# Four scalings of the attention output in one go on GpSimd, instead of one after each of four masks

**Profiler page.** The page is one execution under the profiler, slowest core; times in us unless marked ns, Lnnn a source line. Parts: engine busy times, 40 slices in busy tenths (PEclk is TensorE's granted clock), DMA queues, the critical chain, the costliest instruction groups (busy, mean ns, idle before and its releaser), DMA issues. The chain is left out here.

```text
span 1234.4 us, 24467 instructions
## 1 busy us (share of the span) xinstructions
PE 1108.5 (90%) x9243; PEld 690.1 (56%) x9258; DVE 792.1 (64%) x2213; ACT 573.2 (46%) x1193; POOL 351.8 (29%) x416
## 2 busy tenths in 40 slices
PE   5789899878999889999999999999999979985898
PEld 3447644456765444455666545456777645662465
DVE  6833487657588444476888667674354576879855
ACT  3759334663425334364444355434543134548443
POOL 2445303100002300023554412216777123532000
PEclk9879999998999989999999999999999999997999
DMA  9000000000041030000000000235666400000001
GB/s 375 37 1 3 1 1 2 1 1 1 1 167 57 2 137 1 0 1 2 2 3 2 2 2 2 91 145 187 190 194 183 137 1 1 3 2 0 1 1 35
DMA packets 23491, 60.85 MB, mean 49 GB/s; under 512 B 3681, under 2 KB 12009, under 8 KB 22480
## 3 DMA queue, kind: packets, MB, share of 16 engines
q1 hardware_dynamic: 18864, 48.92, 11.3%
q0 software_dynamic: 4512, 10.37, 2.7%
HBM read 52.95 MB, written 8.29 MB: 50 GB/s over the span
## 5 line engine op out<-in xcount | busy, mean ns | idle before, releaser
L860 ACT ACTIVATE PT<-PS 128x384 f32<-128x384 f32 (+1 forms) x320 | 153.2, 531 | 185.8 <-PE PS L673 138.3
L793 DVE CUSTOM_DVE_ANT_0 junk<-PS,TRI 128x128 bf16<-128x128 f32 (+1 forms) x384 | 112.7, 353 | 3.9 <-PE PS L654 0.2
L269 PE MATMUL PS<-identb 128*128 128x512 bf16 x420 | 103.7, 386 | 6.4 <-PEq L626 1.8
L911 POOL TENSOR_TENSOR OD<-OD 128x256 f32<-128x256 f32 x24 | 17.4, 725 | 271.3 <-DVE OD L832 271.3
L654 PE MATMUL PS<-KS,QM 32*128 32x128 f32 (+1 forms) x768 | 86.8, 347 | 7.5 <-DVE QM L827 6.6
L901 POOL TENSOR_SCALAR_AFFINE_SELECT PT<-PT 128x512 f32<-128x512 f32 x96 | 60.9, 634 | 102.8 <-ACT PT L860 102.8
L832 DVE RECIPROCAL OD<-OD 128x256 f32<-128x256 f32 x40 | 69.9, 1747 | 30.9 <-ACT OD L868 25.9
L673 PE MATMUL PS<-QM,KS 32*128 32x256 f32 (+1 forms) x768 | 88.5, 348 | 0.0
L654 PEld LDWEIGHTS PS<-KS,QM 32*128 32x128 f32 x768 | 65.6, 184 | 30.2 <-DVE QM L827 16.6
L742 PE MATMUL PS<-PT,CST 128*32 128x256 f32 (+1 forms) x1280 | 75.4, 353 | 0.0
L1148 POOL TENSOR_TENSOR ROT<-RC,RS 128x512 f32<-128x512 f32 x16 | 20.3, 1270 | 176.2 <-DVE RS L1137 174.9
(11 more groups left out here) (374 smaller groups left out, 2610.9 us busy)
## 6 DMA issues: line engine op xcount, KB each, us to landing
WD<-w2d_in SPq DMA_DIRECT2D x47, 256.0 KB, 2.9
WU<-w2u_in SPq DMA_DIRECT2D x1, 5632.0 KB, 17.4
WA<-wl_in SPq DMA_DIRECT2D x1, 5137.0 KB, 16.1
GB<-gate_rows SPq DMA_DIRECT2D x8, 512.0 KB, 8.0
WU<-chosen SPq DMA_DIRECT2D x16, 256.0 KB, 5.4
WB<-wb_in SPq DMA_DIRECT2D x1, 3208.0 KB, 18.8
WA<-wa_in SPq DMA_DIRECT2D x1, 2560.0 KB, 15.9
WA<-w2s_in SPq DMA_DIRECT2D x6, 384.0 KB, 16.9
```

What stands on the lines that cost most here:

```text
L269: pe.matmul(PS[:, bank, :].rearrange("p (a n) -> p a n", a=4), identb[:], identb[:].rearrange("p (a n) -> p a n", a=1).to_broadcast([P, 4, ...
L793: last = dve.tensor_tensor_reduce(junk[:, s, m * P:m * T + P], PS[:, s, m * T:m * T + (m + 1) * P], TRI[:, (1 - m) * P:T], 1.0, NEG, ALU.a ...
L860: act.activation(PT[:, g % 3, st_slot(k), 0:W], PS[:, st_bank(g, k), 0:W], ACT.Exp, scale=scale).then_inc(S["at_exp"], 1)
```

**Timings so far.**

| | us |
|---|---|
| median of 3 runs | 1236.14 (1236.13 to 1236.3) |
| the profiled execution | 1236.14 |
| its span, first to last instruction | 1234.4 |
| PE busy in the span | 1108.5 (90%) |
| DVE busy | 792.1 (64%) |
| ACT busy | 573.2 (46%) |
| POOL busy | 351.8 (29%) |
| the 32 masks, L548, each | 0.633 |
| the 16 scalings, L543, each | 0.729 |

**Task.**

```python
q, k = rope(x @ wq), rope(x @ wk)
s = softcap * tanh((q @ k.T) * scale / softcap)
s = where(causal, s, -inf)
p = softmax(s)            # exp(s) / sum(exp(s)); the kernel divides after p @ v
x = x + (p @ v) @ wo
```

**Modification.** GpSimd's part of the attention is rewritten. Before, it scaled one unit of the batch behind after each of the pairs 2, 3, 4 and 5 of a batch (p % 8), each behind that pair's mask. After, it scales all four units behind the mask of pair 2, and the masks of pairs 3, 4 and 5 come behind all four. For the last batch the four scalings come at the end in both. The instructions, their operands and their waits are the same.

```diff
                 @block.gpsimd
                 def _(pool):
-                    def scaled(g):
-                        b, u = quad(g)
-                        pool.wait_ge(S["cap_wide"], d["cap_wide"] + g + 1)
-                        pool.wait_ge(S["cap_copied"], d["cap_copied"] + g + 1)
-                        o = QT[:, u, b * T:(b + 1) * T]
-                        pool.tensor_tensor(o, o, RB[:, u, :], ALU.mult).then_inc(S["cap_scaled"], 1)
+                    def scaled(b):
+                        for u in range(UNITS):
+                            g = b * UNITS + u
+                            pool.wait_ge(S["cap_wide"], d["cap_wide"] + g + 1)
+                            pool.wait_ge(S["cap_copied"], d["cap_copied"] + g + 1)
+                            o = QT[:, u, b * T:(b + 1) * T]
+                            pool.tensor_tensor(o, o, RB[:, u, :], ALU.mult).then_inc(S["cap_scaled"], 1)
 
                     for p in range(NPAIR):
                         pool.wait_ge(S["cap_exp"], d["cap_exp"] + p + 1)
                         v = PT[:, p % 6].rearrange("p h (a n) -> p (h a) n", a=4)[:, 0:8:2, :]
                         pool.affine_select(v, v, [[0, 4], [1, P]], ALU.is_ge, 0.0, base=0,
                                            channel_multiplier=-1).then_inc(S["cap_masked"], 1)
-                        if p >= 8 and 2 <= p % 8 < 2 + UNITS:
-                            scaled(UNITS * (p // 8 - 1) + p % 8 - 2)
-                    for u in range(UNITS):
-                        scaled(UNITS * (B - 1) + u)
+                        if p % 8 == 2 and p >= 8:
+                            scaled(p // 8 - 1)
+                    scaled(B - 1)
```

**After the run.** Slower: a run takes 0.60% more time than it did.

| | kernel before | changed kernel |
|---|---|---|
| median, us | 1236.14 (1233.16 to 1236.3, 4 runs) | 1242.26 (1238.07 to 1245.52, 4 runs) |
| ratio to before, 95% interval | | 1.0060 (1.0032 to 1.0089) |
| span of the profiled execution, us | 1234.4 | 1239.3 |
| mean granted clock of TensorE in it | 0.967 | 0.963 |

The change makes the kernel slower. The ratio times 1236.14 is 7.4 us, with 4.0 to 11.0 us as its interval; the forecast was 4.9 us. Three more runs of the changed kernel are on record, 1242.95, 1243.25 and 1246.23 us; the median of all seven is 1243.25. The two profiled spans differ by 4.9 us too, but that is a coincidence, as the table further down shows.

A forecast was written before the change was run, and what follows sets the result against it. TensorE and ScalarE together were taken to bound the attention stage. Delayed masks cost 1.1 + 1.9 + 1.9 = 4.9 us over three groups, giving 1241.0 us, range 1239.2 to 1242.8 us.

The forecast's parts named there:

- Which wait arises: TensorE, three times in the stage: three more scalings (2.08 us) before a mask with 0.17 us to spare; product about 1.9 us later.
- What of the waits reaches the end: Attention stage: about 1.1 us remain in the first group after ScalarE's slack, the whole 1.9 us in second and third.
- The sum: Three groups of the stage: 1.1 + 1.9 + 1.9 = 4.9 us, with all later stages starting that much later.
- a lower clock after the standstills: TensorE, after standing still three times: a lower clock would add to the sum; no size given.
- The way to no change: TensorE regains some 0.5 us in each of several rounds, leaving under 2 us, 1238.0 us; no change had chance 0.09.
- Nothing waits for the scalings that now come earlier: GpSimd in the attention stage: no work waits for the scalings moved earlier; no size given.

**Why the prediction was too low.**

The kernel became slower because TensorE, which limits this attention stage together with ScalarE, waits three times (once in each of the batches 1 to 3, the three groups) for a mask of GpSimd that now comes behind four scalings instead of one, and because TensorE's granted clock then drops to 0.50 for a stretch behind each wait. In the profiles the first costs 5.0 us and the second 4.6, together the 9.56 us by which the stage grew, from 39.28 to 48.84; it is measured from the last product ahead of the first late mask to the start of the last output projections. The ratios of two comparisons, 1.0060 (1.0032 to 1.0089) and 1.0079 (1.0053 to 1.0104), give 7.4 and 9.7 us. The forecast was 1241.0 us, 4.9 us more, with a range up to 1242.8. The median of the changed runs, 1242.26, lies just inside it, but 1.0060 times the 1236.14 us of before is 1243.6.

- **Which wait arises: right.** The prediction said that three more scalings ahead of one mask, 2.08 us, meet a slack of 0.17 us and make a product start 1.9 us late in each of three groups. The waits in the trace were 1.88, 2.14 and 1.88 us.
- **What of the waits reaches the end: right.** It gave 1.1 us for the first group, where ScalarE has slack, and 1.9 for each of the others. With TensorE kept busy by small matmuls during the waits, which leaves the masks just as late but the clock at 1.00, the groups cost 1.12, 1.89 and 1.97 us.
- **The sum: wrong, by a term that was left out.** The prediction named a lower clock after the standstills as something that "would add to the sum" and priced it at nothing. This is the step that failed. It cost 2.20 - 1.12 = 1.1, 3.78 - 1.89 = 1.9 and 3.58 - 1.97 = 1.6 us in the three groups, nearly as much again as the waits; in a second pair of profiles of these two kernels 1.4, 1.6 and 1.5. Of the 1.9 some 0.3 us are a longer wait, 2.14 us, behind scalings that started later. The price could be read in the trace of the kernel before: behind its last wait in this attention (2.87 us) the clock was 0.50 for 3.4 us, and 32 projection matmuls took 8.83 us, where two groups of 16 had taken 3.72 each at full clock, so about 1.4 us more. The first group pays less than the others: of its stretch, only about 2.5 us (3.0 in the second pair) lie ahead of the next tanh, worth half of that, and behind it TensorE runs ahead of ScalarE again.
- **The way to no change: wrong.** The prediction held it possible that TensorE regains 0.5 us in each of several rounds, which would leave under 2 us; the waits alone cost 5.0. TensorE does catch up with ScalarE in the first group, where that was in the sum. In the second the output projection follows the late product and ScalarE stands idle (2.64 us before, 6.48 after); in the third no scores are left, so there is nothing to run ahead of.
- **"Nothing waits for the scalings that now come earlier": right.** With the four scalings in a row one mask later, behind both masks of the quad, the stage took 39.29 us and the kernel's ratio was 1.0009 (0.9989 to 1.0029). Neither batching as such nor GpSimd's load costs anything here.

What stays open is when a wait brings the low clock. It did so behind all six waits of two profiles of the changed kernel. It did not in the one profile where only the third group was batched, behind a wait of the same 1.88 us, nor in the one profile with two scalings ahead of each late mask, behind three waits of 0.5 us; but five of that kernel's ten runs have a mean granted clock of 0.963 or 0.964, under every run of the kernel before on the same chip, so the short waits may bring low clock in some executions. Six cases out of six in two executions are also not six independent ones. What TensorE did just before is not all that decides: with the four scalings behind both masks of the quad the stage took 39.29 us against 39.28 before, at full clock and with the same 2.87 us wait at its end, and behind this wait the clock dropped in the kernel before (8.83 us for the projections) and stayed at 1.00 in the other (7.14). The execution's position against the clock's control may decide. The Trainium skill says of the clock ("TensorE: Matmul & The Clock Gate", Part 1) that the control runs freely and does not restart with the kernel, so that one kernel has different numbers of slow matmuls from run to run. The pieces outside the stage agree with that: with the same program ahead of the stage they took 95.98 to 100.25 us. The same wait of 2.87 us with and without a drop, four times each in eight profiles, fits it too, but no run here proves it.

Timing alone is weak on the size of the clock's part: on one chip the changed kernel and the one with filling differ by 2.2 us in the median, and their ratios 1.0079 and 1.0053 have overlapping intervals. The 4.6 us rest on the stage in two profiles of each, 48.84 and 48.73 against 44.26 and 44.22. The mean granted clock of every run, which does not tell where in the kernel it was low, points the same way beyond the profiled ones: 0.960 to 0.966 in all 13 runs of the changed kernel, 0.967 to 0.970 in all 19 with filling.

**What to carry to other kernels.**

Before moving work on a side engine, look at what sits right behind it in that engine's queue: here two masks belong to one product, extra work between them cost 5 us of waits, and the same work behind the pair cost nothing. When a change makes TensorE wait where its work sets the pace, put in the sum a term for work at half clock behind each wait, with a chance of its own, and widen the range upward by it; look in the trace of before for work behind a wait that ran at the lower clock, and take the price from there. Compare a stage between two marks in both traces, not only the spans: here the stage grew by 9.56 us while the two spans differed by 4.9.

**What the runs showed of the hardware.**

- A wait of TensorE of only 1.87 to 2.14 us, with dense work on both sides, was followed by granted clock 0.50 in six cases of six in the changed program; one of 1.88 us in another program was not. The low clock began between 1.0 us after the wait's end and, in one case, 0.2 us before it, and lasted 3.4 us. Fourteen bf16 matmuls of 256 columns (1.70 us) in that wait, leaving it idle for 0.26 us, kept the clock at 1.00 in six waits of six.
- At clock 0.50 the same group of row-sum matmuls took up to 1.53 us against 0.83, and the output projection that lay partly in such a stretch 4.80 us against 3.72.
- Behind one and the same wait of 2.87 us, the same 32 matmuls took 8.83 us (granted clock 0.81 over them) in four of eight profiles and 7.14 us (1.00) in four.
- The part of the program ahead of the change took 95.98 to 100.25 us in eight profiles, with granted clock 1.00 or 0.83 in the same ten microseconds.
